# Row-maximum pieces two to a slot in the attention, and the feed-forward transposes one row tile later in the Wo block

## The edit

In the attention the 40 pieces of a head go two to each of the 20 slots; before they went to slots 0 to 18, two to a slot and three to slots 0 and 9, and slot 19 had none. `times_v` is cut in two halves, and TensorE's order in a slot becomes scores, piece, half of `times_v`, piece, other half. The transpose of a head's maxima and the writing of them move from the end of slot 19 to the slot after it: on TensorE after that slot's scores, on VectorE before its pieces. In the Wo block the transposes for the feed-forward, and the two copies out of them, are those of tile i-2 (copies: i-3) in a step and not of tile i-1 (copies: i-2). The instructions are the same in kind and number.

```diff
--- before.py
+++ after.py
@@ -816,7 +816,7 @@
         assert NX * 2 % 2 == 0 and NQ % 2 == 0
         per_slot = [[] for _ in range(NGH)]
         for k in range(NI):
-            per_slot[k * (NGH - 1) // NI].append(k)
+            per_slot[k * NGH // NI].append(k)
 
         XLEAD, LAG_PV, P_RING, PT_RING = NGH + 8, 3, 2, 4
         assert PAIR % PT_RING == 0 and PAIR % P_RING == 0
@@ -834,19 +834,19 @@
 
             last_lag = XLEAD + LAG_PV
 
-            def look(t, y, last):
+            def look(t, y):
                 def at(lag):
                     g0 = y - lag
-                    if g0 < 0 or (last and g0 >= PAIR):
+                    if g0 < 0 or t * 2 + g0 // NGH >= HEADS:
                         return None
                     g0, more = g0 % PAIR, g0 // PAIR
                     return t + more, g0 // NGH, g0 % NGH
                 return at
             for y in range(last_lag):
-                slot(look(0, y, False))
+                slot(look(0, y))
             for t in range(HEADS // 2):
                 for y in range(last_lag, last_lag + PAIR):
-                    slot(look(t, y, t == HEADS // 2 - 1))
+                    slot(look(t, y))
 
         c3 = ctx.enter_context(ExitStack())
         xq = sb("xq", [P, 2, S], F16, c3)
@@ -1001,43 +1001,44 @@
                     pe.wait_ge(s_nm.sem, s_nm.done(head))
                     pe.transpose(sx[0:ST, (u * NX + NI) % 2, 0:P], nm[:, u, :], ident[:, :]).then_inc(s_T.sem, 1)
 
-                def times_v(t, u, g):
+                def times_v(t, u, g, half):
                     m, first, last, pieces = groups3[g]
                     n = (t * 2 + u) * NGH + g
-                    pe.wait_ge(s_lo[by_pool[g]].sem, s_lo[by_pool[g]].done(low_index(t, u, g)))
-                    if first:
-                        pe.wait_ge(s_o.sem, s_o.room((t * 2 + u) * NQ + (NQ - 1 - m)))
-                    c0 = 0
-                    for kt, q0, w in pieces:
-                        head = bass.ds(t * 2 + u, 1)
+                    if half == 0:
+                        pe.wait_ge(s_lo[by_pool[g]].sem, s_lo[by_pool[g]].done(low_index(t, u, g)))
+                        if first:
+                            pe.wait_ge(s_o.sem, s_o.room((t * 2 + u) * NQ + (NQ - 1 - m)))
+                    blocks = [(kt, (q0 + j * P - m * CHUNK) // P) for kt, q0, w in pieces for j in range(w // P)]
+                    middle = len(blocks) // 2
+                    head = bass.ds(t * 2 + u, 1)
+                    for b in range(middle) if half == 0 else range(middle, len(blocks)):
+                        kt, tile = blocks[b]
+                        c_out = tile * CHUNK
                         v_hi_at = v_rows[:, kt, head, 0:DV].rearrange("p a c -> p (a c)")
                         v_lo_at = v_rows[:, kt, head, DV:DV + D].rearrange("p a c -> p (a c)")
-                        for j in range(w // P):
-                            tile = (q0 + j * P - m * CHUNK) // P
-                            c_out = tile * CHUNK
-                            p_hi = pt_pair[:, n0(u, g) % PT_RING, 0, c0:c0 + P]
-                            p_lo = pt_pair[:, n0(u, g) % PT_RING, 1, c0:c0 + P]
-                            pe.matmul(ob[:, m % 2, c_out:c_out + DV], p_hi, v_hi_at,
-                                      start=(first and c0 == 0), stop=False, skip_group_check=True)
-                            pe.matmul(ob[:, m % 2, c_out:c_out + D], p_hi, v_lo_at,
-                                      start=False, stop=False, skip_group_check=True)
-                            mm = pe.matmul(ob[:, m % 2, c_out:c_out + DV], p_lo, v_hi_at,
-                                           start=False, stop=(kt == 2 * m + tile), skip_group_check=True)
-                            c0 += P
-                    mm.then_inc(s_PV.sem, 1)
+                        p_hi = pt_pair[:, n0(u, g) % PT_RING, 0, b * P:(b + 1) * P]
+                        p_lo = pt_pair[:, n0(u, g) % PT_RING, 1, b * P:(b + 1) * P]
+                        pe.matmul(ob[:, m % 2, c_out:c_out + DV], p_hi, v_hi_at,
+                                  start=(first and b == 0), stop=False, skip_group_check=True)
+                        pe.matmul(ob[:, m % 2, c_out:c_out + D], p_hi, v_lo_at,
+                                  start=False, stop=False, skip_group_check=True)
+                        mm = pe.matmul(ob[:, m % 2, c_out:c_out + DV], p_lo, v_hi_at,
+                                       start=False, stop=(kt == 2 * m + tile), skip_group_check=True)
+                    if half == 1:
+                        mm.then_inc(s_PV.sem, 1)
 
                 def slot(at):
-                    x, z, w = at(0), at(XLEAD), at(XLEAD + LAG_PV)
+                    x, turn, z, w = at(0), at(1), at(XLEAD), at(XLEAD + LAG_PV)
                     if z:
                         scores(*z)
-                    if x:
-                        t, u, q = x
-                        for k in per_slot[q]:
-                            item(t, u, k)
-                    if w:
-                        times_v(*w)
-                    if x and x[2] == NGH - 1:
-                        turn_max(x[0], x[1])
+                    if turn and turn[2] == NGH - 1:
+                        turn_max(turn[0], turn[1])
+                    todo = per_slot[x[2]] if x else []
+                    for half in range(2):
+                        if half < len(todo):
+                            item(x[0], x[1], todo[half])
+                        if w:
+                            times_v(*w, half)
                 pe.wait_ge(s_unset.sem, s_unset.done(1))
                 pe.wait_ge(s_guard.sem, s_guard.done(1))
                 slots(pe, slot)
@@ -1112,19 +1113,19 @@
                                         ALU.mult).then_inc(s_o.sem, 1)
 
                 def slot(at):
-                    x, z, w = at(0), at(XLEAD + 1), at(XLEAD + LAG_PV)
+                    x, turn, z, w = at(0), at(1), at(XLEAD + 1), at(XLEAD + LAG_PV)
                     if z and not by_pool[z[2]]:
                         low_halves(v, *z)
+                    if turn and turn[2] == NGH - 1:
+                        maxima(turn[0], turn[1])
                     if x:
                         t, u, q = x
                         for k in per_slot[q]:
                             maximum(t, u, k)
-                        if per_slot[q] and per_slot[q][-1] == NI - 1:
+                        if q == NGH - 1:
                             row_maxima(t, u)
                     if w:
                         output(*w)
-                    if x and x[2] == NGH - 1:
-                        maxima(x[0], x[1])
                 for u in range(2):
                     v.sem_inc(d_ms.sems[u], 16)
                 v.wait_ge(s_shift.sem, s_shift.done(2))
@@ -1251,8 +1252,8 @@
                                                    wo_pair[:, b, k, n * CH:(n + 1) * CH],
                                                    start=(k == 0 and a == b), stop=(k == KT - 1 and a == 1))
                         mm.then_inc(s_mm.sem, 1)
-                    if st.has(-1, ST):
-                        i, u = st.item(-1), st.slot(-1)
+                    if st.has(-2, ST):
+                        i, u = st.item(-2), st.slot(-2)
                         pe.wait_ge(s_xn.sem, s_xn.done(i))
                         pe.wait_ge(s_xlo.sem, s_xlo.room(i))
                         for k in range(KT):
@@ -1269,8 +1270,8 @@
                                  scale=col(wfac, O_)).then_inc(s_wohi.sem, 1)
 
                 def step(st):
-                    if st.has(-2, ST):
-                        i = st.item(-2)
+                    if st.has(-3, ST):
+                        i = st.item(-3)
                         a.wait_ge(s_t5.sem, s_t5.done(i))
                         a.activation(xnT[:, 0, :, bass.ds(i * P, P)], tp5[:, :, :], ACT.Copy
                                      ).then_inc(s_xhi.sem, 1)
@@ -1284,7 +1285,7 @@
                         a.wait_ge(s_rs.sem, s_rs.done(i))
                         a.activation(ap4[:, u, :, :], ap4[:, u, :, :], ACT.Identity,
                                      bias=st4[:, u, 15:16], scale=st4[:, u, 14:15]).then_inc(s_ap.sem, 1)
-                pipeline(a, step, 2, 2, ST)
+                pipeline(a, step, 2, 3, ST)
 
             @block.vector
             def _(v):
@@ -1328,7 +1329,7 @@
                         v.wait_ge(s_t5.sem, s_t5.room(i))
                         v.tensor_scalar(xn[:, u, :], xres[:, u, :], s2[:, 12:13], s2[:, 14:15], ALU.subtract,
                                         ALU.mult).then_inc(s_xn.sem, 1)
-                pipeline(v, step, 2, 2, ST)
+                pipeline(v, step, 2, 3, ST)
         c4.close()
 
 
```

## What the kernel has to compute

```python
q, k, v = (layernorm(x) @ W for W in (Wq, Wk, Wv))   # q and k also get a rotary embedding
logits = where(causal, q @ k.T, -1e9) / sqrt(64)     # per head, 2048 x 2048
x = x + layernorm(softmax(logits) @ v @ Wo)
x = x + layernorm(ffn(layernorm(x)))                 # NF4 weights, silu(gate) * up, down
```

## Where the time went without the edit

| | us |
|---|---|
| median of the runs | 3033.65 |
| the profiled execution's own time | 3033.45 |
| its span | 3031.7 |
| busy in the span: TensorE matmul / VectorE / ScalarE / GpSimd | 2744.6 / 2112.7 / 1826.0 / 607.0 |
| attention, 720 to 1120 us: TensorE matmul / VectorE / ScalarE / GpSimd busy | 373.98 / 301.45 / 356.78 / 323.52 of 400 |
| Wo block, 1330 to 1420 us: TensorE matmul / VectorE / ScalarE busy | 80.98 / 46.91 / 17.89 of 90 |

### Its profile

One profiled execution on the slowest core, in us unless ns is written; L12 is line 12 of the kernel. 1 busy time (PEld: TensorE's weight loads), 2 busy tenths in 40 slices (PEclk: granted clock), 3 DMA queues, 4 the chain that ended last, 5 costly groups with the idle time before them and its releaser, 6 DMA issues. The chain is left out here.

```text
span 3031.7 us, 54798 instructions
## 1 busy us (share of the span) xinstructions
PE 2744.6 (91%) x19792; PEld 1477.4 (49%) x19792; DVE 2112.7 (70%) x3538; ACT 1826.0 (60%) x2467; POOL 607.0 (20%) x399
## 2 busy tenths in 40 slices
PE   4997999789999999859979999999999999999996
PEld 2543444357777777724434444444444444444442
DVE  6864555577777777335547777877878787777866
ACT  3612344249888888822237676667766767776642
POOL 0100000048787877800120000000000000000002
PEclk9998999879999999979989999999999999999998
DMA  4352222322222222032111111111111111111124
GB/s 142 107 170 93 63 83 83 90 71 65 78 63 77 78 78 65 7 117 77 70 63 49 50 49 50 49 49 50 50 49 50 50 49 49 50 49 49 49 70 166
DMA packets 88651, 213.63 MB, mean 70 GB/s; under 512 B 14032, under 2 KB 18512, under 8 KB 88144
## 3 DMA queue, kind: packets, MB, share of 16 engines
q1 hardware_dynamic: 88400, 210.36, 22.3%
HBM read 174.59 MB, written 35.72 MB: 69 GB/s over the span
## 5 line engine op out<-in xcount | busy, mean ns | idle before, releaser
L1465 PE MATMUL gp<-region,wgu 128*128 128x512 f16 x4224 | 931.5, 383 | 25.9 <-DVE wgu L399 22.6
L352 ACT ACTIVATE dequant<-dequant,offsets 128x512 f32<-128x512 f32 x992 | 655.3, 713 | 112.4 <-DVE dequant L375 48.1
L1465 PEld LDWEIGHTS gp<-region,wgu 128*128 128x128 f16 x4224 | 416.0, 99 | 537.7 <-issue 44.0
L892 POOL TENSOR_TENSOR pt_pair<-probs,pt_pair 128x1024 f16<-128x1024 f32 (+1 forms) x256 | 523.8, 2072 | 165.4 <-ACT probs L1059 163.5
L1478 PE MATMUL yp<-wd,inter 128*128 128x512 f16 x2112 | 465.8, 381 | 30.1 <-DVE wd L399 23.0
L1087 DVE TENSOR_REDUCE mx<-sx 128x1 f32<-128x512 f32 (+3 forms) x640 | 359.7, 604 | 123.5 <-PE sx L993 92.2
L307 POOL TENSOR_TENSOR st<-st,eps 128x1 f32<-128x1 f32 x64 | 25.3, 395 | 1832.9 <-DVE st L1177 1590.1
L1054 ACT ACTIVATE pt_pair<-st,coef 128x1024 f16<-128x1024 f32 (+1 forms) x320 | 319.4, 998 | 113.8 <-PE st L974 100.9
L710 PE MATMUL pq<-region,wt_pair 128*128 128x512 f16 x1536 | 334.0, 381 | 19.2 <-DVE wt_pair L761 19.2
L381 DVE TENSOR_TENSOR dequant<-dequant 128x512 f32<-128x512 f32 x496 | 341.2, 688 | 10.0
L1478 PEld LDWEIGHTS yp<-wd,inter 128*128 128x128 f16 x2112 | 206.4, 98 | 285.9 <-issue 32.5
(11 more groups left out here) (121 smaller groups left out, 3355.7 us busy)
## 6 DMA issues: line engine op xcount, KB each, us to landing
qk_pairs<-r_pair SPq DMA_DIRECT2D x128, 128.0 KB, 2.1
k<-qk_pairs SPq DMA_DIRECT2D x48, 256.0 KB, 5.3
dequant<-in_down_codes SPq DMA_DIRECT2D x44, 256.0 KB, 2.8
dequant<-in_down_scales SPq DMA_DIRECT2D x88, 128.0 KB, 3.1
dequant<-in_gate_codes SPq DMA_DIRECT2D x40, 256.0 KB, 2.7
dequant<-in_gate_scales SPq DMA_DIRECT2D x80, 128.0 KB, 3.0
dequant<-in_up_codes SPq DMA_DIRECT2D x40, 256.0 KB, 2.8
dequant<-in_up_scales SPq DMA_DIRECT2D x80, 128.0 KB, 3.1
```

Source lines behind the costliest of these rows:

```text
L352: a.activation(line[:, k % 4, :], code7, ACT.Identity, scale=slope, bias=offsets[:, k:k + 1]).then_inc(s_L.sem, 1)
L892: eng.tensor_tensor(pt_pair[:, n0(u, g) % PT_RING, 1, 0:w], probs[:, n0(u, g) % P_RING, 0:w], pt_pair[:, n0(u, g) % PT_RING, 0, 0:w], ALU. ...
L1465: mm = pe.matmul(gp[:, e % 2, m, :], wgu[par][:, m, a, col0:col0 + P], xnT[:, b, k, tok], start=(k == 0 and a == b), stop=(k == KT - 1 and ...
```

## Timing with the edit

Run time went down by 1.7%.

The changed kernel takes 2980.36 us (median of 4 runs, 2978.9 to 2980.66) against 3032.98 us; the ratio is 0.9827, with a 95% interval of 0.9811 to 0.9842. That is 53 us less, against the 51 us of the forecast (2983 us). The sum was met, but neither of its two terms was: one came out too large and the other too small.

What follows compares the result with a forecast made beforehand. Both places were taken as bound by TensorE and what it waits for, with ScalarE the attention's next bound. 3033.65 - 31 (attention) - 20 (Wo block) = 2983 us, range 2958 to 3009.

Steps and rivals of the forecast that it cites:

- its two terms: Attention 31 us less, and Wo block 20 us less.
- the Wo block is a ring: Wo block: transposes wait for the same step's normalised rows, VectorE's next step for those transposes; a step takes 14.76 us.
- TensorE's own step at 13.2 us: Wo block: TensorE's step without the wait, 14.76 - 1.55 = 13.2 us.
- VectorE's chain of work at about 12.4: Wo block: two subtractions and the norms, about 12.4 us, fit under TensorE's 13.2.
- 1.55 us x 15 = 20 us: Wo block: transposes one tile later find rows long there; 1.55 us x 15 tiles, less the ends, 20 us.
- The 14.76 us that the forecast took for a step: Wo block: one step's length, from VectorE's 1362.82 to 1377.58 us.
- The waits of the slots with three pieces: Attention: the third piece finds both banks taken; two pieces a slot remove 2 x 16 x 0.57 = 18 us.
- the empty slot cost nothing to fill: Attention: losing the empty slot costs nothing; no time was set against the gain.
- half a product ahead of the second piece hides part of its wait: Attention: half a product with V hides second pieces' waits, put at half of the other 27 us, 13 us.
- the rest of the waits come from VectorE being late: Attention: the other 27 us of reduction waits lie mostly where VectorE comes late.
- The case for slower: Attention: VectorE limits, pieces hold up ScalarE's buffers, late maxima delay heads; 2 us a head, 3045 us; slower 0.04.

## Looking back

### Why the prediction was right in its sum, and wrong in both terms

The main cause, twice over, is that TensorE waits less for VectorE: in the steady steps of the Wo block no longer at all, in the attention for 27.8 us and not 45.1. In the Wo block this gave 30.5 us (measured with that part alone: 3001.44 against 3031.91 us), in the attention 21.1 us (from there to 2980.36 us; 19.5 us by the span of the stage).

- **That the Wo block is a ring, and that one tile of delay opens it: right.** Before, the transposes for the feed-forward waited for VectorE in each step, and VectorE's next step began behind them and ScalarE's copy of them, for which it waited 2.50 us:

```profile
1393.95 1.02 ACT L1275 ACTIVATE region<-tp 128x1024 f32 x1 [6.23 <-PE tp L1259]
...
1395.16 1.23 DVE L1302 TENSOR_TENSOR region<-tp,region 128x1024 f32 x1 [2.50 <-ACT region L1275]
```

  After, TensorE is busy 120.00 of 120 us and a step is its own 12.11 us. VectorE keeps that pace; its wait for the copy is down to between 0.2 and 0.7 us a step:

```profile
1355.78 1.23 DVE L1303 TENSOR_TENSOR region<-tp,region 128x1024 f32 x1 [0.69 <-ACT region L1276]
```

  The forecast had TensorE's own step at 13.2 us and VectorE's chain of work at about 12.4; both were too high. The chain takes 11.8 us of a VectorE step of 12.47 us, the rest being the wait of 0.69 us above, so it fits under 12.11 us too.
- **The size of that term, 1.55 us x 15 = 20 us: wrong, it measured 30.5 us, and 32.7 us by the projection's span.** The 1.55 us were the mean of eight waits, 12.4 us in all. TensorE's timeline before shows that they are not of one kind (start, us, instruction, [idle before <-releaser]):

```profile
1378.44 1.10 PE L1259 MATMUL tp<-ident,xn 128*128 128x128 f32 x8 [0.76 <-DVE xn L1329]
...
1392.72 1.10 PE L1259 MATMUL tp<-ident,xn 128*128 128x128 f32 x8 [1.94 <-DVE xn L1329]
...
1406.98 1.09 PE L1259 MATMUL tp<-ident,xn 128*128 128x128 f32 x8 [1.93 <-DVE xn L1329]
...
1423.50 11.73 PE L1250 MATMUL ap<-wo_pair,oT 128*128 128x512 f16 x48
1435.49 1.09 PE L1259 MATMUL tp<-ident,xn 128*128 128x128 f32 x8 [0.26 <-DVE xn L1329]
```

  Where a wait is short, the matmuls ahead of it had run longer (11.73 us for 48, not 10.52) and ate the slack; the step was no shorter for it (14.26 us from 1392.72 to 1406.98 and 14.27 us from 1421.22 to 1435.49). The mean of the waits thus understates what the ring cost. The right term was the ring's length less TensorE's own work: 14.26 - 12.11 = 2.15 us a step, times 15 = 32 us. The 14.76 us that the forecast took for a step was one of the three longer ones. The Trainium skill (Perfetto Trace Analysis, Tensor Engine Instruction) says that the profiler computes a matmul's end and does not observe it; the rows are in line with that: by the matmul records even the long waits are 1.92 to 1.95 us, less than the 2.15 us that came back, and by the weight loads that stand ahead of the matmuls up to 2.44 us, more than that.
- **The waits of the slots with three pieces, 2 x 0.57 us a head, 18 us: they went, but 7.6 us came of it.** With the pieces spread and the product with V whole the kernel took 2993.85 us, against 3001.44 us with the Wo block's change alone. The two slots lost 1.38 us a head, and slots 10 to 19 of the same head grew by 0.90 us. The moved pieces' own work is in that (about 0.2 us each, from the start of a 512-column piece to the next instruction's), and the statement that the empty slot cost nothing to fill fell with it: slots 18 and 19 are 0.21 and 0.17 us longer. Two new or longer waits are in it too: of the scores for ScalarE's exponential in slot 15 (0.18 us), and for the reduction in slot 17 (0.96 and 0.24 us by the weight loads, 0.82 before). The rest of the growth was not taken apart, and no run has the spreading without the moved transpose. That transpose brought a wait into slot 0, 0.36 us in the slot's length.
- **That half a product ahead of the second piece hides part of its wait, 13 us: right in kind, and in size by luck.** With the cut taken out the kernel is 13.5 us slower (11.9 us by the span of the attention). The 13 us were half, a guess, of 27 us of waits in the matmul records; in those the cut takes away only 1.4 us of waits for the reductions (21.6 against 20.2 us, 660 to 1200 us) and 3.1 us of waits for the copy of the maxima, while by the weight loads the waits for the reductions fall from 44.0 to 29.7 us. The cut pays in slots 3 and 5 above all, a little in 7 and 17, and not in the first: with the cut in the first slot alone the kernel took 2991.47 us, in the other slots alone 2980.68 us.
- **That the rest of the waits come from VectorE being late: right.** With the low halves of the small groups (an exponential less its float16 copy) given to GpSimd no wait for a reduction is left in a steady head, and the kernel took 2963.37 us. This also shows that ScalarE's exponentials did not set the pace after the change.
- **The case for slower** (pieces inside the product hold up ScalarE's buffers, the late maxima delay the next head) did not come about: no wait of ScalarE for the product with V is among the waits of the kernel after (660 to 1200 us). The copy of the maxima was late by 0.6 us a head in the kernel without the cut, and removing that wait alone took it from 2993.85 to 2991.47 us, which is within the noise of the two runs. Its price does not come out of its terms either: 2 us a head are 32 us, which on top of the forecast is 3015 us and not 3045.

That the total was met so closely is luck, since two errors cancelled: 10 to 13 us too little for the Wo block, about 10 us too much for the attention.

### What to carry to other kernels

Where two engines go round in a ring, size the gain of opening it by the step's length less the work of the engine that becomes the limit (2.15 us a step here, where the mean wait was 1.55); the listed waits understate it wherever that engine happened to be late itself. In a pipeline over several engines a wait that is taken away is not yet time: compare the length of each slot before and after, because a wait removed at one place can come back some slots later, as 0.36 us did here from slot 0 to slot 3. Cutting a long block of TensorE work around a piece that waits for a reduction was worth 13.5 us here, and all of it came from the slots where the reductions were late.

### What the runs showed of the hardware that I had not expected

The granted clock fell and the time hardly changed. In the Wo block before, the granted clock was 0.50 between 1364.5 and 1367.9 us, the lower level of 1.2 GHz, after TensorE had waited 1.95 us ahead of its transposes; over 1350 to 1500 us, in which this happened four times while waits of that length stood in most steps, it was 0.95. Filling most of that wait with transposes of the unit matrix brought it to 1.00 and the projection only from 222.5 to 220.8 us, because TensorE had about 2 us of slack in a step and the slower matmuls used that up first: 48 of them took 11.73 us and not 10.52 after the fall at 1422.6 us, and the step stayed at 14.27 us. Behind the other three falls the steps were 14.76, 15.41 and 14.40 us, which adds up to those 1.7 us or so. The Trainium skill (TensorE: Matmul & The Clock Gate, A second HAM failure mode) says that short idle times between groups of matmuls make the clock go up and down and cost throughput. The trace agrees on the clock; the cost here was 1.7 us, since TensorE was not the limit of that loop.
